# The layout of the high digit's one-hot in a sort by source node

**Trace summary.** One profiled execution on the slowest core, in us unless ns is written; L12 is line 12 of the kernel. 1 busy time (PEld: TensorE's weight loads), 2 busy tenths in 40 slices (PEclk: granted clock), 3 DMA queues, 4 the chain that ended last, 5 costly groups with the idle time before them and its releaser, 6 DMA issues. The chain is left out here.

```text
span 16200.6 us, 219405 instructions
## 1 busy us (share of the span) xinstructions
PE 10585.1 (65%) x68328; PEld 9007.6 (56%) x68328; DVE 7091.9 (44%) x11156; ACT 2239.7 (14%) x4844; POOL 10129.0 (63%) x11164
## 2 busy tenths in 40 slices
PE   3929999999566236666616788881788882455551
PEld 2817777777455236665614677771577771445451
DVE  3724444444577425656522455552355553211111
ACT  0001111111233111111101111110111110000000
POOL 0055555555566657777752777775777776477776
PEclk9997877777666558888855777775677775555555
DMA  6011111111455347777721555552555552222221
GB/s 282 0 39 42 43 41 41 42 40 42 80 101 101 64 108 192 189 191 190 189 66 40 110 117 121 119 116 46 109 119 119 118 117 53 41 54 53 54 53 38
DMA packets 3584742, 1489.57 MB, mean 92 GB/s; under 512 B 2831101, under 2 KB 3429634, under 8 KB 3577878
## 3 DMA queue, kind: packets, MB, share of 16 engines
q1 hardware_dynamic: 3241538, 823.94, 23.5%
q0 software_dynamic: 325568, 548.54, 14.4%
q10 hardware_dynamic: 17556, 116.14, 1.7%
HBM read 914.41 MB, written 573.34 MB: 92 GB/s over the span
## 5 line engine op out<-in xcount | busy, mean ns | idle before, releaser
L934 POOL DMA_INDIRECT t_rows<-KV,t_index x3136 | 3011.2, 960 | 981.9 <-issue 923.1
L365 POOL DMA_INDIRECT sorted_rows<-rank_row,rank_place x1568 | 1564.8, 998 | 1322.5 <-ACT rank_row L520 875.7
L934 POOL DMA_INDIRECT m_rows<-T,m_index x1568 | 1693.1, 1080 | 492.1 <-issue 455.7
L934 POOL DMA_INDIRECT g_rows<-HN,g_index x1568 | 1479.3, 943 | 631.1 <-issue 477.6
L756 POOL DMA_INDIRECT heads<-pj_res,pj_idx x490 | 484.3, 988 | 1508.9 <-issue 1070.0
L1677 PE MATMUL g_sum_ps<-g_rows,g_same 128*128 128x64 f32 x3136 | 719.3, 424 | 912.2 <-DMA g_rows<-HN,g_index 890.5
L1677 PEld LDWEIGHTS g_sum_ps<-g_rows,g_same 128*128 128x128 f32 x3136 | 683.6, 330 | 989.5 <-issue 989.5
L438 PE MATMUL rank_total<-rank_high,rank_low 128*128 128x294 bf16 (+3 forms) x2744 | 1165.9, 579 | 0.0
L1427 PE MATMUL t_head_ps<-t_heads,t_same 128*128 128x64 f32 x6272 | 1015.9, 330 | 0.0
L1451 PE MATMUL t_sum_ps<-t_vals,t_same 128*128 128x65 f32 x6272 | 1002.9, 327 | 2.6 <-DVE t_vals L1386 2.6
L1660 DVE TENSOR_TENSOR g_same<-g_row_ps,g_seg 128x1024 f32<-128x1024 f32 x196 | 240.0, 1225 | 1721.5 <-PE g_row_ps L1670 1721.5
(11 more groups left out here) (310 smaller groups left out, 23921.4 us busy)
## 6 DMA issues: line engine op xcount, KB each, us to landing
part<-t_out SPq DMA_DIRECT2D x392, 264.0 KB, 5.1
heads<-zeros ACTq DMA_DIRECT2D x49, 2048.0 KB, 48.8
m_heads<-heads SPq DMA_DIRECT2D x196, 512.0 KB
part<-m_out SPq DMA_DIRECT2D x196, 512.0 KB, 5.6
t_heads<-heads SPq DMA_DIRECT2D x392, 256.0 KB
part<-a_out SPq DMA_DIRECT2D x196, 320.0 KB, 2.8
a_rows<-sorted_rows SPq DMA_DIRECT2D x196, 292.0 KB, 3.8
rank_heads<-heads SPq DMA_DIRECT2D x196, 288.0 KB
```

The lines of the kernel that those rows point to most:

```text
L365: gp.indirect_dma_start(C.sorted_rows, bass.IndirectOffsetOnAxis(ap=place[k][:, t:t + 1], axis=0), row[k][:, t, :], None).then_inc(scatter ...
L934: gp.indirect_dma_start(self.rows[k][:, t, :], None, self.table, bass.IndirectOffsetOnAxis(ap=self.slot[index][k][:, t:t + 1], axis=0))\
```

**Old kernel.**

- time, median of 3 runs: 16203.16 us (16186.22 to 16300.67)
- span of the profiled execution: 16200.6 us
- PE busy: 10585.1 us (65%)
- POOL busy: 10129.0 us (63%)
- PE weight loads busy: 9007.6 us (56%)
- DVE busy: 7091.9 us (44%)
- ACT busy: 2239.7 us (14%)
- POOL idle before the sort's scatters: 1322.5 us, most of it ended by ACT's `rank_row`

**Task.**

```python
def _L0_gnn_ref(x, edge_indices, W, src_attn, dst_attn):
    row, col = (edge_indices[0], edge_indices[1])      # row = src, col = dst
    xp = (x @ W.T).reshape(n, H, HD)
    src_score = (xp * src_attn).sum(-1)
    dst_score = (xp * dst_attn).sum(-1)
    e = jax.nn.leaky_relu(src_score[row] + dst_score[col], negative_slope=NEG_SLOPE)
    m = jax.ops.segment_max(e, row, num_segments=n)
    ex = jnp.exp(e - m[row])
    den = jax.ops.segment_sum(ex, row, num_segments=n)
    alpha = ex / den[row]
    vals = xp[col] * alpha[:, :, None]
    return jax.ops.segment_sum(vals, row, num_segments=n).reshape(n, H * HD)
```

**Change tried.** The sort's high one-hot becomes [P, G, NT], each tile's 98 values contiguous, instead of [P, NT, G]. A new iota with one value a column, and a new helper, write it; the product of the picks and the counting matmuls read it in the new layout. The low one-hot, and the one-hots of the stage that counts the nodes, keep the old layout.

```diff
+    C.iota1 = pr.sb("iota1", [P, P], BF16)
...
+            gp.iota(C.iota1[:, :], [[1, P]], base=0, channel_multiplier=0,
+                    allow_small_or_imprecise_dtypes=True).then_inc(s.sem, 1)
...
+def one_hot_by_tile(v, iota1, out, digit, g):
+
+    n = out.shape[2]
+    return v.tensor_tensor(out[:, :, :], iota1[:, 0:n].unsqueeze(1).to_broadcast([P, G, n]),
+                           digit[:, bass.ds(G * g, G)].unsqueeze(2).to_broadcast([P, G, n]), ALU.is_equal)
...
-        high = [sb(f"high{k}", [P, NT, G], BF16) for k in range(2)]
+        high = [sb(f"high{k}", [P, G, NT], BF16) for k in range(2)]
...
-                    one_hot(v, C.iota8, high[k % 2], C.hi_s, g).then_inc(onehot.sem, 1)
+                    one_hot_by_tile(v, C.iota1, high[k % 2], C.hi_s, g).then_inc(onehot.sem, 1)
...
-                                              high[k % 2][:, :, b * B:(b + 1) * B].rearrange("p c t -> p t c"), ALU.mult)
+                                              high[k % 2][:, b * B:(b + 1) * B, :], ALU.mult)
...
-                                     high[k % 2][:, :, t].unsqueeze(1).to_broadcast([P, n, NT]), start=False, stop=True,
+                                     high[k % 2][:, t, :].unsqueeze(1).to_broadcast([P, n, NT]), start=False, stop=True,
```

More of the change, by code:

```diff
@@ L114, in _ @@
                     allow_small_or_imprecise_dtypes=True).then_inc(s.sem, 1)
-            gp.wait_ge(s.sem, 4)
+            gp.iota(C.iota1[:, :], [[1, P]], base=0, channel_multiplier=0,
+                    allow_small_or_imprecise_dtypes=True).then_inc(s.sem, 1)
+            gp.wait_ge(s.sem, 5)
             gp.affine_select(out=C.ident[:, :], in_=C.ident[:, :], compare_op=ALU.not_equal, fill=1.0, base=0,
@@ L120, in _ @@
                              pattern=[[1, P]], channel_multiplier=-1).then_inc(s.sem, 1)
-            gp.wait_ge(s.sem, 6)
+            gp.wait_ge(s.sem, 7)
 def zero_heads(pr, zeros, buffers):
```

**Outcome.** Change in run time: -5.2%.

The changed kernel takes 15385.79 us (median of 4 runs, 15384.69 to 15399.66) against 16212.06 us before (median of 4 runs). The comparison over all these runs gives a ratio of 0.9482, 95% interval 0.9457 to 0.9508; the two medians alone give 0.9490. The profiled execution has a span of 15397.6 us against 16200.6 us, 803.0 us less. The sort's scatters run from 1236.4 to 3296.0 us, 2059.6 us, where they ran from 1239.7 to 4101.6 us, 2861.9 us. So 802.3 of the 803.0 us lie in the sort.

The account below looks back on a forecast made before the run. It took TensorE to bound the sort before, and POOL to be as slow as TensorE after. A group going from about 14.6 to 10.9 us saves 3.7 x 196 = 725 us, giving 15,480 us, range 15,370 to 15,800 us.

Parts of the forecast that it names:

- the sort goes at TensorE's pace before: Sort by source, kernel before: TensorE busy throughout, setting a pace of 14.4 to 15.3 us a group.
- the counting doesn't follow the clock while the rest does: TensorE in the sort: counting costs 5.6 us a group at any clock; the rest is 6.9 us at full clock.
- the counting falls from 5.6 to about 1.5 us a group: Counting matmuls on TensorE: a contiguous operand brings 3136 columns to 1.3 us at full clock, about 1.5 us with loads.
- 0.42 ns a column: Contiguous price on TensorE, taken from two 128-column matmuls starting 0.05 us apart; the strided price was 1.78 ns.
- POOL then sets the pace: Sort after the change: POOL as slow as TensorE, eight scatters needing 10.4 us, some 10.7 us with waits between groups.
- a group falls from 14.6 to 10.9 us: Sort, per group of tiles: 3.7 us less, over 196 groups 725 us less.
- The eight scatters at 1.3 us each: POOL in the sort: 0.997 us a scatter plus an estimated 0.3 us to the next, 10.4 us for eight.
- The 0.3 us added for waits between groups: POOL in the sort: waits between groups bring eight scatters from 10.4 to some 10.7 us.
- the 0.2 us from 10.7 to 10.9 us: Sort, per group: POOL's need was put at some 10.7 us, the forecast group at 10.9 us.
- TensorE would need 10.6 us a group: TensorE in the changed sort: 8.4 us a group at full clock, 10.6 us at a clock of 0.79.
- the denser columns might bring the clock down to its lower level for the whole stage: Risk in the sort: clock 0.5, 16.8 us a group, about 16,630 us; chance of slower by over 1% 0.03.
- VectorE's changes don't count: VectorE, off the path: product from 0.867 to about 0.5 us for 392 columns; new one-hot may cost 0.3 us more.

**Why the prediction was right, and where it was off.**

The main cause of the measured gain is the moving operand of the counting matmuls (the operand that streams through TensorE column by column). With its values 16 bytes apart TensorE took 1.78 ns a column, 2.8 us for seven matmuls of 1568 columns and 5.6 us a group of eight tiles; contiguous, it takes 0.46 to 0.48 ns a column and 1.5 us a group. Shown by two runs: with the contiguous layout for the matmuls alone the kernel took 15392.7 us, and with it for VectorE's product alone 16205.6 us, beside 16212.8 us of the kernel before.

- That the sort goes at TensorE's pace before, and that the counting doesn't follow the clock while the rest does: right. Before, TensorE was busy in all of every full stretch of the sort. Seven counting matmuls took 2.79 us at a granted clock of 1.00 and 2.81 us at 0.50, while other matmuls started 0.05 us and 0.11 us apart.
- That the counting falls from 5.6 to about 1.5 us a group: right, at 0.72 + 0.76 = 1.48 us. The price it was worked out from, 0.42 ns a column, is a little off its own row: 0.05 us over 128 columns is 0.39 ns.
- That POOL then sets the pace: right. With a memset of 0.97 us added to POOL in each of the 196 groups the sort's scatters took 2263.1 us instead of 2059.6 us, 203.5 us more, and the kernel 15587.9 us, 202 us over the changed kernel's median of 15385.8 us.
- That a group falls from 14.6 to 10.9 us, 3.7 us less: this is the mis-sized term. The eight scatters at 1.3 us each (10.4 us) were right, as the measured period is 10.5 us. The 0.3 us added for waits between groups, and the 0.2 us from 10.7 to 10.9 us, for which no source was named, did not exist: POOL's gap is 0.30 us from each scatter to the next, from one group to the next as well. 14.6 - 10.5 = 4.1 us, times 196 groups is 804 us, which is the 802 us by which the sort's scatters became shorter; 3.7 x 196 gave 725 us, and 15,480 us instead of 15,386 us.
- That TensorE would need 10.6 us a group, with 8.4 us at full clock and a clock that stayed at 0.79: wrong in both factors, and the errors partly cancel. The granted clock rose to 0.95 to 0.97. TensorE was busy 366 of 400 us, 9.6 us a group, which at 0.97 would be some 9.3 us at full clock (an estimate) and not 8.4. Part of the difference shows in the timelines: the sixteen 128-column matmuls that lay out the destination ids took 1.94 us in one group of the changed kernel, where they took 0.89 us before, both at a granted clock of 1.00. Why is not shown. It cost nothing, as TensorE still had 34 us of 400 to spare, and after its first scatter POOL waited for no other engine.
- That the denser columns might bring the clock down to its lower level for the whole stage: it did not happen; the granted clock went up.
- That VectorE's changes don't count: right. Its product fell to 0.56 us (0.5 was said), its one-hot rose by 0.41 us (0.3 was said). With the slow product put back and one more one-hot a group the kernel took 15392.7 us, the same.

The counting became 4.1 us a group cheaper and the group 4.1 us shorter. That the two are equal is chance: TensorE's busy time fell by more, from 14.6 to 9.6 us a group, and POOL's 10.5 us is where the gain stopped.

**What to carry to other kernels.**

Look at how many bytes lie between the neighbouring values of a matmul's moving operand, and compare the start-to-start time with that of a contiguous matmul: if a column costs several times as much (here 1.78 ns against 0.46) and costs the same at either level of the clock, suspect the read. A layout that is good for the engine that writes it (with the tile innermost the one-hot took VectorE 0.56 us, not 0.97) can cost far more on the engine that reads it (4.1 us a group on TensorE), so put the contiguous axis where the busiest engine reads, even if the writer becomes slower. Before adding up a gain, find the next engine in line and its floor per step, here eight scatters of POOL at 1.3 us: that floor, and not what was taken off TensorE, set the new time. By these traces more work taken from TensorE would bring nothing here, as POOL no longer waits for it.

**What the runs showed of the hardware.**

- Moving operand, bf16, by the distance of its values, start to start over seven matmuls of 1568 columns at the clock's higher level (2.4 GHz): contiguous 0.46 ns a column, 4 bytes 0.49, 8 bytes 0.91, 16 bytes 1.78. From 4 bytes on the price is near in proportion to the distance, or, which is the same up to 16 bytes, 1.8 to 2.0 ns for every 16 bytes passed over; only a distance above 16 bytes would tell the two apart, and none was tried. At the lower level (1.2 GHz) the contiguous columns took 0.85 ns and those 16 bytes apart still 1.8.
- The stationary operand of these matmuls (the low one-hot, which is loaded as weights) has its values 16 bytes apart in both kernels. In the changed kernel such a load took 150 ns on average where a contiguous one took 98 ns, and the loads (busy 344 of 400 us) overlapped the matmuls (busy 366 of 400 us).
- The same stage was granted a clock of 0.71 to 0.80 with the 16-byte stride, TensorE counting as busy all the time; 0.95 to 0.97 with the contiguous operand and some idle time; and 1.00 with the 8-byte stride at 99% busy. With the 16-byte stride set back for the matmuls alone it was 0.72 to 0.80, so the granted clock went with the operand of the counting matmuls and not with VectorE's product. By what rule is not shown here.
- Four semaphore increments of POOL between two scatters took no time that can be seen: the gap stayed 0.30 us. A memset of 128 x 1024 fp32 took 0.97 us and moved the next scatter by 0.83 us, as it started at once behind a scatter and left 0.17 us to the next, where two scatters have 0.30 us between them.
